# Attention scores on four 32-row groups of TensorE, with per-head masked keys and new instruction orders

**Trace summary.** One profiled execution on the slowest core, in us unless ns is written; L12 is line 12 of the kernel. 1 busy time (PEld: TensorE's weight loads), 2 busy tenths in 40 slices (PEclk: granted clock), 3 DMA queues, 4 the chain that ended last, 5 costly groups with the idle time before them and its releaser, 6 DMA issues.

```text
span 184.1 us, 3315 instructions; the slowest of 8 cores (181.0 to 184.1 us)
## 1 busy us (share of the span) xinstructions
PE 153.7 (83%) x1122; PEld 132.3 (72%) x1122; DVE 143.6 (78%) x276; ACT 124.9 (68%) x323; POOL 96.1 (52%) x73
## 2 busy tenths in 40 slices
...
GB/s 112 78 131 146 291 81 275 191 191 294 213 84 91 84 154 334 309 0 4 0 0 2 5 0 0 4 0 0 4 2 0 4 2 0 4 0 0 4 51 63
DMA packets 8672, 14.74 MB, mean 80 GB/s; under 512 B 784, under 2 KB 4560, under 8 KB 8656
## 3 DMA queue, kind: packets, MB, share of 16 engines
...
HBM read 13.94 MB, written 0.59 MB: 79 GB/s over the span
## 4 chain that ended last, share of the span: by engine, by line
PE 57%; POOL 19%; issue 9%; DVE 8%; ACT 5%; POOLq 1%; DVEq 0%; ACTq 0%
PE ps L1036 27%; POOL hs L495 10%; PE ps L1138 8%; PE ps L1185 6%; PE ps L1210 3%; PE ps L1172 3%; POOL th L495 3%; PE ps L1174 3%; PE ps L1173 3%; PE ps L1013 2%; ACT ps L742 2%; PE ps L1105 1%; POOL hs L486 1%; POOL rstd L688 1%; DVE hs L486 1%
## 5 line engine op out<-in xcount | busy, mean ns | idle before, releaser
L742 ACT ACTIVATE ps<-delta,A_neg 128x255 f32<-128x255 f32 x64 | 27.1, 462 | 3.8 <-DVE hs L873 3.0
L873 DVE TENSOR_TENSOR_SCAN hs<-ps,hs 128x512 f32<-128x512 f32 x24 | 28.3, 1208 | 1.3 <-POOL hs L486 1.3
L1066 PE MATMUL ps<-ident,hs 128*128 128x128 f32 x96 | 19.1, 364 | 8.0 <-POOL hs L495 7.7
L813 ACT ACTIVATE P<-ps,nb 128x128 f32<-128x128 f32 (+1 forms) x64 | 24.5, 411 | 1.2 <-DVE nb L976 1.0
L688 POOL TENSOR_TENSOR rstd<-var_eps,half_neg 128x2 f32<-128x2 f32 (+1 forms) x10 | 6.4, 636 | 33.0 <-DVE var_eps L896 32.7
L1066 PEld LDWEIGHTS ps<-ident,hs 128*128 128x128 f32 x96 | 15.8, 191 | 10.7 <-POOL hs L495 10.3
L538 POOL TENSOR_TENSOR Kx<-k_parts,head 128x1024 fp32r<-128x1024 f32 x6 | 11.4, 1895 | 19.6 <-DVE k_parts L948 15.0
L924 DVE SCALAR_TENSOR_TENSOR th<-th,ps 128x256 f32<-128x256 f32 x32 | 12.9, 414 | 9.1 <-ACT gate L771 7.6
L495 POOL TENSOR_TENSOR hs<-hs,cs 128x1024 f32<-128x1024 f32 x7 | 16.5, 2363 | 0.5 <-DVE hs L873 0.3
L976 DVE TENSOR_REDUCE nb<-ps 128x2 f32<-128x384 f32 (+1 forms) x24 | 13.9, 595 | 2.3 <-PE ps L1174 2.3
L486 POOL TENSOR_TENSOR hs<-du,bs 128x1024 f32<-128x1024 f32 x4 | 9.5, 2372 | 11.0 <-DVE hs L486 11.0
...
## 6 DMA issues: line engine op xcount, KB each, us to landing
...
w_raw<-wupT SPq DMA_DIRECT2D x1, 1024.0 KB, 12.0
...
```

The source lines that it names most:

```text
L742: last = act.activation(dA[g % len(dA)][:, h, 1:], delta[j][:, h, 1:], ACT.Exp, scale=A_neg[:, h, i:i + 1])
L813: last = act.activation(dst, bank(j, "B", kind, u, b)[:, n * wid:(n + 1) * wid], ACT.Exp, bias=nb[:, u % 2, q, h:h + 1], accum_out=den[:, ...
L873: dve.tensor_tensor_scan(flat, dA[(j * NS + i) % len(dA)].rearrange("p h t -> p (h t)"), flat, 0.0, ALU.mult, ALU.add).then_inc(scn.sem, 1)
L1066: last = nc.tensor.matmul(y[:, t * D + h * P:t * D + (h + 1) * P], hs_slots[(j * NP + n) % STATES][:, m, h, t * P:(t + 1) * P], ident[:], ...
```

**Old kernel.**

- median of 3 runs: 186.64 us (186.47 to 187.06)
- span of the profiled execution, slowest core: 184.1 us (cores 181.0 to 184.1)
- TensorE matmul busy: 153.7 us (83%), 1122 matmuls
- VectorE busy: 143.6 us (78%), 276 instructions
- ScalarE busy: 124.9 us (68%), 323 instructions
- GpSimd busy: 96.1 us (52%), 73 instructions

**Computes.**

```python
q, k, v = (qkv[0], qkv[1], qkv[2])            # 16 heads, head dim 16
kc = jnp.concatenate([kp[:, :, :-1], kp[:, :, 1:]], axis=-2)
diff = C + qa[:, None] - ka[None, :]          # C = WINDOW = 64
base = (diff >= 0) & (diff <= WINDOW)
scores = jnp.einsum('bhncd,bhnkd->bhnck', qc, kc) * SCALE
scores = jnp.where(mask[None, None], scores, -jnp.inf)
attn = jax.nn.softmax(scores, axis=-1)
out = jnp.einsum('bhnck,bhnkd->bhncd', attn, vc)
```

**Patch.** q is kept as it lies in PSUM, all 128 partitions with two groups `g` of 8 heads; 32 partitions hold a pair of heads. `half` is a 0/1 mask for the even and the odd head of each pair. k is written twice under that mask, once as a high and once as a low part, so no separate spread is left (`kx`, `head` and `k_parts` are gone). A score round `b` fills four PSUM banks, one for each 32-row group `r`: round 0 has queries 0 to 127 of all 16 heads, rounds 1 and 2 have queries 128 to 255 of one `g` each. Each product of 32 rows is done three times (low x high, high x low, high x high). `P0`, `P1`, `nb` and `den` are larger, and their waits change with them.

```diff
-            [int(b) if b else None for _, _, b in words])
+            [tuple(map(int, b.split(","))) if b else () for _, _, b in words])
...
-        q_hi = sb("q_hi", [P, UNITS, T], F32R)
-        q_lo = sb("q_lo", [P, UNITS, T], F32R)
-        k_parts = sb("k_parts", [P, UNITS, T], F32R)
-        Kx = sb("Kx", [P, 2, HU, T], F32R)
+        q_hi = sb("q_hi", [P, DH, T], F32R)
+        q_lo = sb("q_lo", [P, DH, T], F32R)
+        Kx_hi = sb("Kx_hi", [P, DH, 2, T], F32R)
+        Kx_lo = sb("Kx_lo", [P, DH, 2, T], F32R)
...
-            elif kind == "kx":
-
-                u = at[0]
...
-                eng.tensor_tensor(Kx[:, u % 2], k_parts[:, u].bitcast(F32).unsqueeze(1).broadcast_to([P, HU, T]),
-                                  head[:].unsqueeze(2).broadcast_to([P, HU, T]), ALU.mult).then_inc(kx.sem, 1)
...
                 elif kind == "q":
                     qm.wait(act, j, 1)
-                    sc.wait(act, j - 1, 3 * UNITS)
-                    for half in range(2):
-                        src = bank(j, "B", kind)[64 * half:64 * half + 64, :].rearrange("p (g t) -> p g t", g=DH)
-                        for rows in (slice(0, 64), slice(64, P)):
-                            last = act.activation(q_hi[rows, half::2, :], src, ACT.Copy, scale=SCALE)
-                    last.then_inc(qh.sem, 1)
+                    sc.wait(act, j - 1, 3 * ROWS)
+                    act.activation(q_hi[:].rearrange("p g t -> p (g t)"), bank(j, "B", kind)[:], ACT.Copy, scale=SCALE
+                                   ).then_inc(qh.sem, 1)
                 elif kind == "k":
+
                     km.wait(act, j, 1)
-                    kx.wait(act, j - 1, UNITS)
-                    for half in range(2):
-                        last = act.activation(k_parts[0:64, half::2, :], bank(j, "B", kind)[64 * half:64 * half + 64, :]
-                                              .rearrange("p (g t) -> p g t", g=DH), ACT.Copy)
+                    sc.wait(act, j - 1, 3 * ROWS)
+                    act.wait_ge(s_half, 1)
+                    for m in range(2):
+                        last = act.activation(Kx_hi[:, :, m], bank(j, "B", kind)[:].rearrange("p (g t) -> p g t", g=DH),
+                                              ACT.Copy, scale=half[:, m:m + 1])
                     last.then_inc(kh.sem, 1)
...
                 elif kind == "score":
 
-                    u, b = at
+                    b = at[0]
                     if b == 0:
-                        kx.wait(pe, j, u + 1)
+                        kc.wait(pe, j, 1)
                         qc.wait(pe, j, 1)
-                    pb = take(j, "B", kind, u, b)
-                    if b == 0:
-                        q0, k_, m_, n, wid = 0, Kx[:, u % 2, :, 0:P], mask0, HU, P
-                    else:
-                        q0, k_, m_, n, wid = P, Kx[:, u % 2, 2 * b - 2:2 * b, T - WIN:T], mask1, 2, WIN
-                    dst = pb[:, :n * wid].rearrange("p (n w) -> p n w", n=n)
-                    nc.tensor.matmul(dst, q_lo[:, u, q0:q0 + P], k_, start=True, stop=False)
-                    nc.tensor.matmul(dst, q_hi[:, u, q0:q0 + P], k_, start=False, stop=False)
-                    nc.tensor.matmul(dst, ident_b[:], m_[:].unsqueeze(1).broadcast_to([P, n, wid]),
-                                     start=False, stop=True).then_inc(sc.sem, 1)
+                    banks = [take(j, "B", kind, b, part=r) for r in range(ROWS)]
+                    groups, queries, keys, mask = ((0, 1), slice(0, P), slice(0, P), mask0) if b == 0 else \
+                        ((b - 1,), slice(P, T), slice(T - WIN, T), mask1)
+                    wid = keys.stop - keys.start
+                    views = [pb[:, :2 * len(groups) * wid].rearrange("p (g m w) -> p g m w", m=2, w=wid) for pb in banks]
+                    for n, g in enumerate(groups):
+                        for q_, k_ in ((q_lo, Kx_hi), (q_hi, Kx_lo), (q_hi, Kx_hi)):
+                            for r in range(ROWS):
+                                rows = slice(32 * r, 32 * r + 32)
+                                nc.tensor.matmul(views[r][:, n], q_[rows, g, queries], k_[rows, g, :, keys],
+                                                 start=n == 0 and q_ is q_lo, stop=False)
+                    for r in range(ROWS):
+                        nc.tensor.matmul(views[r].rearrange("p g m w -> p (g m) w"), ident_b[:],
+                                         mask[:].unsqueeze(1).broadcast_to([P, 2 * len(groups), wid]), start=False,
+                                         stop=True).then_inc(sc.sem, 1)
                 elif kind == "ptrans":
                     u, b = at
-                    ex.wait(pe, j, 3 * u + min(b + 2, 3))
+                    g, first = u // 2, HU * (u % 2)
+                    ex.wait(pe, j, ROWS * (g + 1) + first // 2 + min(b, 1) + 1)
```

More of the change, by code:

```diff
@@ L28 @@
 UNITS = H // HU
+ROWS = 4
 WIN = T - 64
@@ L52 @@
[L52 to L71, removed]
@@ new lines @@
+        0.A.ffn.0.3@2 1.S.sum.5 0.A.ffn.0.4@4 0.A.ffn.0.5@1 0.A.ffn.0.6@3 0.A.ffn.0.7@7 1.S.sum.6 1.S.sum.7
+        0.A.down.0.0.0@5 0.A.down.0.0.1 0.A.down.0.0.2 0.A.down.0.0.3 0.A.down.0.1.0@7 0.A.down.0.1.1
+        0.A.down.0.1.2 0.A.down.0.1.3 1.A.turn.0@2 1.A.ffn.0.0@1 1.A.ffn.0.1@5 0.B.turn.1@2 1.A.ffn.0.2@6
+        1.A.ffn.0.3@0 0.B.k@2 0.B.q@7 1.A.ffn.0.4@3 1.A.ffn.0.5@4 1.A.down.0.0.0@6 0.B.score.0@7,0,5,1
+        1.A.ffn.0.6@2 1.A.ffn.0.7@3 0.B.v@7 1.A.down.0.0.1 1.A.down.0.0.2 0.B.score.1@2,4,0,3 1.A.down.0.0.3
@@ new lines @@
+        1.A.down.0.1.0@5 1.A.down.0.1.1 1.A.down.0.1.2 1.A.down.0.1.3 0.B.ptrans.0.0@7 0.B.score.2@6,2,4,1
+        0.B.ptrans.0.1@0 0.B.ptrans.0.2@3 0.B.ptrans.1.0@5 0.B.ptrans.1.1@7 0.B.ptrans.1.2@6
+        0.B.ptrans.2.0@0 1.B.turn.1@2 0.B.ptrans.2.1@3 0.B.pv.0@6 1.B.k@4 1.B.q@1 0.B.ptrans.2.2@3
+        0.B.rd.0@7 0.B.ptrans.3.0@2 0.B.ptrans.3.1@5 0.B.ptrans.3.2@0 1.B.score.0@3,2,4,7 0.B.pv.1@1
+        0.B.rd.1@0 1.B.v@3 1.B.score.1@2,0,6,5 0.B.out_proj@3 1.B.ptrans.0.0@2 1.B.ptrans.0.1@4
@@ new lines @@
+        1.B.ptrans.0.2@3 1.B.score.2@7,0,1,2 1.B.ptrans.1.0@5 1.B.ptrans.1.1@4 1.B.ptrans.1.2@3
+        1.B.ptrans.2.0@6 0.C.turn.2@5 1.B.pv.0@3 1.B.rd.0@7 0.C.ffn.1.0@4 1.B.ptrans.2.1@0 1.B.ptrans.2.2@7
+        1.B.ptrans.3.0@3 0.C.ffn.1.1@5 0.C.ffn.1.2@4 1.B.ptrans.3.1@0 1.B.ptrans.3.2@7 0.C.ffn.1.3@1
+        1.B.rd.1@5 1.B.pv.1@7 0.C.ffn.1.4@2 1.B.out_proj@0 0.C.ffn.1.5@5 0.C.ffn.1.6@2 0.C.ffn.1.7@7
+        1.C.turn.2@3 0.C.down.1.0.0@0 0.C.down.1.0.1 0.C.down.1.0.2 1.C.ffn.1.0@3 1.C.ffn.1.1@6
@@ L82 @@
[L82 to L91, removed]
@@ new lines @@
+        0.S.sizes.2 1.S.dA.4 1.S.dA.5 1.S.dA.6 1.S.dA.7 0.S.ternary.2 1.S.dA.8 1.S.dA.9 1.S.dA.10 0.A.turn.0
+        1.S.dA.11 1.S.dA.12 0.A.ffn.0.0 1.S.dA.13 0.A.ffn.0.1 1.S.dA.14 0.A.ffn.0.2 0.A.ffn.0.3 1.S.dA.15
+        0.A.high.0 0.A.ffn.0.4 0.A.high.1 0.A.ffn.0.5 0.A.ffn.0.6 0.A.ffn.0.7 0.A.high.2 0.A.high.3
+        1.S.high2.0 1.A.turn.0 1.S.high2.1 0.B.turn.1 1.A.ffn.0.0 1.A.ffn.0.1 1.A.ffn.0.2 1.A.ffn.0.3 0.B.k
+        1.A.high.1 0.B.q 1.A.ffn.0.4 1.A.ffn.0.5 0.B.score.0.0 1.A.ffn.0.6 1.A.ffn.0.7 0.B.score.0.1
@@ new lines @@
+        0.B.score.0.2 0.B.score.0.3 0.B.score.1.0 0.B.score.1.1 0.B.score.1.2 0.B.score.1.3 0.B.ptrans.0.0
+        0.B.score.2.0 0.B.ptrans.0.2 0.B.score.2.1 0.B.ptrans.1.0 0.B.ptrans.1.2 1.B.turn.1 0.B.score.2.2
+        0.B.score.2.3 0.B.ptrans.2.0 1.B.k 1.B.q 0.B.ptrans.2.2 0.B.rd.0 0.B.ptrans.3.0 0.B.ptrans.3.2
+        1.B.score.0.0 1.B.score.0.1 0.B.rd.1 1.B.score.0.2 1.B.score.0.3 1.B.score.1.0 1.B.score.1.1
+        1.B.ptrans.0.0 1.B.score.1.2 1.B.score.1.3 1.B.ptrans.0.2 1.B.score.2.0 1.B.ptrans.1.0
@@ L94 @@
+        1.B.ptrans.1.2 0.C.turn.2 1.B.score.2.1 1.B.score.2.2 1.B.rd.0 1.B.ptrans.2.0 1.B.score.2.3
+        0.C.ffn.1.0 0.C.ffn.1.1 1.B.ptrans.2.2 1.B.ptrans.3.0 1.B.ptrans.3.2 0.C.ffn.1.2 1.B.rd.1
+        0.C.ffn.1.3 0.C.ffn.1.4 0.C.high.1 0.C.ffn.1.5 0.C.ffn.1.6 0.C.high.2 1.C.turn.2 0.C.ffn.1.7
+        1.C.ffn.1.0 1.C.ffn.1.1 1.C.ffn.1.2 1.C.high.0 1.C.ffn.1.3 1.C.ffn.1.4 1.C.ffn.1.5 1.C.ffn.1.6
+        1.C.high.2 1.C.ffn.1.7
     """,
@@ L106 @@
[L106 to L115, removed]
@@ new lines @@
+        1.A.aggr.0 1.A.eps.0 0.A.down.0.0 1.A.apply.0 0.A.down.0.1 0.A.norm.1 1.A.turn.0 0.A.aggr.1
+        0.A.eps.1 0.A.apply.1 0.B.turn.1 1.A.ffn.0.0 1.A.ffn.0.1 1.A.gate.0.0 1.A.gate.0.1 1.A.high.0
+        1.A.ffn.0.2 1.A.ffn.0.3 1.A.gate.0.2 1.A.gate.0.3 0.B.k 0.B.q 1.A.ffn.0.4 1.A.gate.0.4 1.A.low.1
+        1.A.ffn.0.5 0.B.score.0.0 1.A.gate.0.5 0.B.score.0.1 1.A.high.2 0.B.score.0.2 1.A.ffn.0.6
+        1.A.ffn.0.7 1.A.gate.0.6 1.A.gate.0.7 1.A.high.3 0.B.score.0.3 0.B.score.1.0 0.B.score.1.1
@@ new lines @@
+        1.A.down.0.0 0.B.score.1.2 0.B.v 0.B.score.1.3 1.A.down.0.1 1.A.norm.1 0.B.score.2.0 1.A.aggr.1
+        1.A.eps.1 0.B.score.2.1 0.B.ptrans.0.1 1.A.apply.1 0.B.ptrans.1.1 0.B.score.2.2 1.B.turn.1
```

(96 more changed lines are left out.)

113 lines of the change are left out of this document (47 added, 66 removed).

**Predicted.** TensorE was taken as the bound from 96 us on, with ScalarE nearly as full. Scores 4.7 us less over both sequences, half a microsecond taken off for holes, the scan's order nothing: 182.4 us, range 178.5 to 186.8.

**Outcome.** The kernel now needs 8.1% more time.

The changed kernel took 201.2 us (200.95 to 203.14, five executions) against 186.64 us before on the same chip: ratio 1.081, interval 1.076 to 1.087. It is 14.6 us slower. The profiled execution spans 199.4 us (cores 193.0 to 199.4); in it die 0 was about 1% longer than die 1, so no difference of a few tenths of a microsecond is read from it.

What follows compares the result with a forecast made beforehand.

Steps and rivals of the forecast that it cites:

- The price of the scores: TensorE's score rounds in attention: four row groups overlap 3 times, so a sequence's scores take 4.8 instead of 7.1 us.
- ScalarE's saving: ScalarE's q copies: four of 0.59 us become one, about 1.8 us less per sequence, so TensorE remains the bound.
- Holes around the rounds of four banks: Score rounds: waiting for four free banks and for sixteen exponentials before the first transpose costs half a microsecond.
- The feared side: Score rounds: row groups do not overlap, products cost 7.2 instead of 2.4 us, end about 191.5 us; slower overall had 0.17.
- The scan's new order I count as nothing, with two microseconds of doubt: The scan: its changed order was counted as no gain or loss, with two microseconds of doubt either way.
- Work taken from TensorE there shortens the kernel: From 96 us to the end: TensorE sets the pace, so less TensorE work shortens the kernel if ScalarE follows.

**Why the prediction was wrong: a stall between two other engines, not the scores.**

The prediction was 182.4 us, range 178.5 to 186.8, faster; measured were 201.2 us against 186.6.

**The main cause.** The new order lets GpSimd start a long subtraction between SBUF tensors (4.5 us for 128x2048, twice; 3.2 us for two of 128x512 later) just before VectorE is to apply a layer norm in SBUF. The application does not get through until GpSimd's instruction ends: three pairs of applications took 4.9, 4.7 and 2.7 us instead of 0.73, all three on the chain of waits. With these subtractions, and those of `w_qkv` and of the down weights, cut into pieces of 256 columns, in the same places, the kernel took 187.4 us against 186.0 for the kernel before; so the stalls and what follows from them were 13.2 of the 14.6 us. With the two subtractions of 4.5 us given to VectorE instead, behind the applications that they held up, it took 191.2 us. The reverse holds too: the kernel before, with nothing but one such subtraction moved right behind the rstd of a norm, took 192.1 us instead of 186.0.

**The price of the scores: right.** The prediction put four overlapping row groups at three times the serial speed and a sequence's scores at 4.8 us instead of 7.1 (twice that difference is 4.6 us; it wrote 4.7). Measured: 24 products over 256 columns in 0.92 us, where 24 x 0.12 = 2.9 us would be serial (3.1 times), 12 over 384 columns in 0.73 us where 12 x 0.18 = 2.2 would be (3.0 times); with the masks 4.9 us. That the kernel then ends earlier by as much is another step, and it missed (below). The Trainium skill ("TensorE: Matmul & The Clock Gate", section "Measured speedup vs the span model") states 3.07 times for four row tiles at 512 columns; the trace has nearly the same at 256 and 384.

**ScalarE's saving, 1.8 us a sequence: right.** Four q copies of 0.59 us became one of 0.60, and ScalarE's busy time fell from 124.9 to 121.2 us.

**Holes around the rounds of four banks, half a microsecond: not contradicted.** With all these subtractions in pieces TensorE was busy 43.6 of the 45 us from 96 us on, against 44.4 before; how much of these 0.8 us the rounds made was not separated. The feared side, row groups that don't overlap at 191.5 us (192.0 with the prediction's own half microsecond for holes), did not come; the loss came by a way that was not named.

**"The scan's new order I count as nothing, with two microseconds of doubt": the step that failed.** The new order of the lists was put at nothing, and it cost 13.2 us by the stalls above. The term spoke of the scan, but the pieces that clashed run at 90, 118 and 166 us, in the attention and the FFNs. They were in the diff: of the three low-part subtractions of the second FFN's weights those of the gate and down weights went from VectorE to GpSimd, and that of the up weights, on GpSimd before too, went to an earlier place. They were looked at as load, if at all, and GpSimd has idle time enough. What was not asked is what VectorE does in the 4.5 us after each starts. Gate and up stand in GpSimd's list directly behind a norm's rstd (1 over the standard deviation), the very result that VectorE waits for to apply that norm, and so does the first of the later 128x512 ones: both engines wait for the same result, and GpSimd started first each time (90.73 against 90.80 us at the first). The order has to be read across two engines. The trace of the kernel before had the length of such an operation, 4.6 us for the up weights at 126.6 us. Not all of VectorE's work is held up. The subtraction for the down weights ran from 139.0 to 143.6 us beside VectorE instructions that read PSUM, and these kept their times (two copies 0.76 us, a product 0.41). The 24 scans of `hs` in the changed kernel, with one operand in PSUM, ran beside a busy GpSimd with hardly any spread (min/median/max ns):

```profile
L849 DVE TENSOR_TENSOR_SCAN hs<-ps,hs x24: 1191/1210/1224, 13.6 to 74.2; 128x512 f32<-128x512 f32 x24
```

The Trainium skill ("SBUF — State Buffer", section "SBUF: two separate sides") states that VectorE and GpSimd share a pair of SBUF ports as "an **exclusive lock**", held for the whole instruction by whichever starts first, and that VectorE wants it in its two-port modes, or with two SBUF inputs against a GpSimd operation that reads SBUF. By that rule the traces agree: a norm application from SBUF to SBUF waited (4.9 us; that it runs in a two-port mode is not in the rows), a product of two SBUF tensors waited (4.35 us instead of 1.22), a scan with a PSUM operand did not (1.19 to 1.22 us); and an eighth of the instruction meant a far shorter wait (1.5 us).

**The stalls cost more than their length.** The three pairs together lost 10.1 us (4.92 + 4.67 + 2.71, less 3 x 0.73). Around the second, TensorE was busy 6.7 of the 10 us from 120 us on, the granted clock of that stretch was 0.66, and the product of probabilities and V took 2.72 us instead of the 1.44 that it takes before. In the kernel before with one subtraction moved, a stall of 4.1 us made the rest of the kernel 5.2 us longer and the measured time 6.1.

**"Work taken from TensorE there shortens the kernel": a second step that missed.** Even with all these subtractions in pieces the kernel is 1.4 us behind the kernel before, though its scores are 4.4 us cheaper over both sequences. The prediction let TensorE sink from 44.4 to 39.7 us of work between 96 and 141 us; that kernel has 43.6 there (ScalarE 38.1, where 37.7 was forecast). Two parts can be read. The norm applications still wait 2.15 us in all (1.56 + 1.29 + 1.49, less 3 x 0.73). And TensorE enters the attention stretch late. The first FFN of sequence 0 starts at 56.6 us in the kernel before:

```profile
56.60 0.56 PE L1036 MATMUL ps<-x_lo,w_up 128*128 128x256 f32 x1
```

and at 69.3 us in the kernel with all subtractions in pieces, whose stretches from 96 us on stand below it:

```profile
69.26 0.49 PE L1023 MATMUL ps<-x_lo,w_up 128*128 128x256 f32 x1
```

```profile
96.00:141.00 45.00, 43.58 (x453) 36.03 (x452) 38.12 (x86) 38.09 (x154) 16.45 (x21) 1.00 0.01 2
141.00:185.00 44.00, 39.05 (x339) 37.52 (x337) 27.20 (x73) 15.79 (x46) 12.17 (x15) 1.00 0.04 13
```

From 96 us TensorE has 43.6 + 39.1 = 82.6 us of work left, against 44.4 + 38.5 = 82.9 in the kernel before: the scores are cheaper, but nearly as much other work was not done yet. The counts say the same: without the score products and masks (120 and 72) 672 matmuls are left from 96 us on, against 644 before, and 28 more at 0.12 us are 3.4 us. That the later start of the FFN is why they were left, and that this ate the gain, is argued from these rows; no run undid the scan's order by itself, and the cause of this part stays open. Only the early weight load was undone, and that made it 1.5 us slower.
